# Attention rounds of two steps with three score buffers, value and job banks that swap, and later w_down loads

## The edit

Scores get a third buffer, so they may run three steps ahead of exp's release; the jobs and the values share the bank pair OJ, a block's values in one half and its jobs in the other, swapped at each block. TensorE's order becomes rounds of two steps: two scores, one job whole, two values. Values use products over all 128 rows instead of two of 64 rows, and VectorE copies one bank instead of adding two. ScalarE takes a product's eviction four steps after it instead of two, and there are four P tiles instead of five. The last three gate tiles stay in SBUF as first tiles of the product pass, and 7 of 12 w_down loads go to the tail.

```diff
-    return (r // 12 + 1) * 128 + 2 + 42 * (u // 4) + 8 * (u % 4)
+    return (r // 12 + 1) * 128 + (2, 40, 80)[u // 4] + 8 * (u % 4)
...
-    return task_step(4 * u + 3) + 8
+    return task_step(4 * u + 3) + 12
...
+UG_AT = []
+for j_ in range(NUG):
+    n_ = 18 + 28 * j_ // 10 if j_ < 96 else 306 + 4 * (j_ - 96)
+    n_ = max(n_ + n_ % 2, UG_AT[-1] + 2 if UG_AT else 0)
+    while n_ in JOB_AT or n_ % 16 == 14:
+        n_ += 2
+    UG_AT.append(n_)
+    JOB_AT[n_] = (1, j_)
...
-    return 17 + 3 * j if j < 96 else 305 + 4 * (j - 96)
...
+    return UG_AT[j]
...
-NPB = 5
+NPB = 4
+NWDA = 5
+HOLD = 0
...
-    return max(n + 1, 16 * b + 3 + j // 2) if b else n + 1
+    return max(n - n % 2, 16 * b + HOLD) if b else n - n % 2
...
-
-    if j < 96:
-        return j % 5, j // 5
-    k = (j - 96) % 3
-    return k, (96 - k + 4) // 5 + (j - 96) // 3
+    return j % 6 if j < 96 else (j - 96) % 4
...
-    P = [carve(oP + k * 2048, BF16, 1024) for k in range(3)] + [carve(oEX + 2048 + k * 2048, BF16, 1024) for k in range(2)]
+    P = [carve(oP + k * 2048, BF16, 1024) for k in range(3)] + [carve(oEX + 2048, BF16, 1024)]
...
-    SC = [ps("SC0"), ps("SC1")]
-    OO, JJ = ps("OO"), ps("JJ")
-    OLO, OHI = OO[:, 0:512], OO[:, 512:1024]
-    J0, J1 = JJ[:, 0:512], JJ[:, 512:1024]
+    SC = [ps("SC0"), ps("SC1"), ps("SC2")]
+    OJ = ps("OJ")
+    HALF = [OJ[:, 0:512], OJ[:, 512:1024]]
...
-    DOWN = [SC[0], SC[1]]
-    OUTP = [JJ, OO]
+    DOWN = [SC[0], OJ]
+    OUTP = [SC[1], SC[2]]
...
-    pe_ug, a_ev, d_um, st_ev = sm("pe_ug"), sm("a_ev"), sm("d_um"), smr("st_ev", 5)
+    pe_ug, a_ev, d_um, st_ev = sm("pe_ug"), sm("a_ev"), sm("d_um"), smr("st_ev", 6)
...
+    def t1_tile(t):
+        return (t + NP - 3) % NP
+
+    def t1_buf(t):
+        return G[t] if t < 3 else TB[t % 4]
...
+    def job_bank(n):
+        return HALF[(n // 16 + 1) % 2]
...
-        return J0 if q < NFT and q % 2 == 0 else J1
+        return SC[2][:, (q % 2) * 512:(q % 2) * 512 + 512] if q < NFT else job_bank(task_step(q))
...
@@ -846,9 +873,11 @@
             if n == 0:
                 PE.wait_ge(a_xt, 32)
                 PE.wait_ge(a_v, 64)
...
-            sc, kk, qd = SC[n % 2], KK[p % 2], QD[b % 3]
+            if n == 2:
+                PE.wait_ge(a_kb, NFT)
+            if n >= 3:
+                PE.wait_ge(a_exp, n - 2)
...
                     else:
                         PE.wait_ge(ld_vt[p % 2], 32 * (p // 2))
-                if b >= 1:
-                    PE.wait_ge(d_t, b)
-                else:
-                    PE.wait_ge(d_nr, NFT // 4)
+                if last_job(16 * b) >= 0:
+                    pe_wait_job(last_job(16 * b))
+                if b >= 2:
+                    PE.wait_ge(d_t, b - 1)
             PE.wait_ge(a_exp, n + 1)
             vt, pt = VT[p % 2], P[n % NPB]
             for u, ch in enumerate(kt(s)):
-                for r, acc in ((0, OLO), (64, OHI)):
-                    mm = PE.matmul(acc, vt[r:r + 64, ch, 64 * hd:64 * hd + 128], pt[r:r + 64, u * 512:(u + 1) * 512],
-                                   start=(s == 0 and u == 0), stop=(s == 15 and u == 1), tile_position=(r, 0))
+                mm = PE.matmul(HALF[b % 2], vt[:, ch, 64 * hd:64 * hd + 128], pt[:, u * 512:(u + 1) * 512],
+                               start=(s == 0 and u == 0), stop=(s == 15 and u == 1))
             mm.then_inc(pe_pv, 1)
...
-
-        for n in range(-1, NSTEP + 1):
-            if n + 1 < NSTEP:
-                scores(n + 1)
-            if n in STEP_UGH and STEP_UGH[n] >= 96:
-                product(STEP_UGH[n], 1)
-            if n - 2 in STEP_TASK:
-                pe_proj(STEP_TASK[n - 2], 1)
-            if n in STEP_NORM:
-                pe_norm(STEP_NORM[n])
+            mm.then_inc(pe_ug, 1)
...
+        def job(n):
+            kind, i = JOB_AT[n]
+            k = JOB_NO[kind, i]
+            if k == 0:
+                PE.wait_ge(d_nr, NFT // 4)
+            if last_job(n - n % 16) == k - 1:
+                PE.wait_ge(d_t, n // 16)
+            else:
+                pe_wait_job(k - 1)
+            if kind == 0:
+                pe_norm(i)
+            elif kind == 1:
+                product(i)
+            else:
+                pe_proj(i)
+
+        for n in range(-2, NSTEP, 2):
+            for m in (n + 2, n + 3):
+                if m < NSTEP:
+                    scores(m)
+            if n in JOB_AT:
+                job(n)
             for m in VALUES_AT.get(n, ()):
                 values(m)
-            if n in STEP_UG:
-                product(STEP_UG[n], 0)
-                if STEP_UG[n] < 96:
-                    product(STEP_UG[n], 1)
-            if n in STEP_TASK:
-                pe_proj(STEP_TASK[n], 0)
...
-            if n - 2 in STEP_UGH:
-                evac(STEP_UGH[n - 2])
+            if n - 4 in STEP_UG:
+                evac(STEP_UG[n - 4])
...
                 if n >= NPB:
                     AC.wait_ge(pe_pv, n - NPB + 1)
-                AC.activation(P[n % NPB], SC[n % 2], AF.Exp, bias=nbias[:, h % 4:h % 4 + 1],
+                AC.activation(P[n % NPB], SC[n % 3], AF.Exp, bias=nbias[:, h % 4:h % 4 + 1],
                               scale=0.125).then_inc(a_exp, 1)
...
-            dv_step(DV.tensor_copy(TO[b % 3], OLO))
-            DV.tensor_tensor(TO[b % 3], OHI, TO[b % 3], ALU.add).then_inc(d_t, 1)
+            DV.tensor_copy(TO[b % 3], HALF[b % 2]).then_inc(d_t, 1)
...
-            for b in block_at(n, 18):
+            for b in block_at(n, 17):
                 block_out(b)
...
-            if n - 2 in STEP_NORM:
-                dv_nred(STEP_NORM[n - 2])
...
         def t1_store(t):
+            if t >= NP - 3:
+                return
...
+            if t >= 3:
+                SY.dma_start(TB[k], tile(t1_scr, t1_tile(t))).then_inc(ld_tb[k], 16)
+            SY.dma_start(UB[k], tile(ug_scr[1], t1_tile(t))).then_inc(ld_ub[k], 16)
...
-        def wd_load(k):
-            if k == 0:
-                SY.wait_ge(pe_kq, NTASK)
-                SY.wait_ge(st_wd, 16 * 24)
-                SY.dma_start(WO, wo_d).then_inc(ld_wo, 16)
-            SY.dma_start(WD[:, 2 * k:2 * k + 2, :], wd_scr[2 * k:2 * k + 2].rearrange("c p h -> p c h")).then_inc(ld_wd, 16)
+            m, e0 = t1_tile(t) // 2, 8 * (t1_tile(t) % 2)
+            SY.dma_start(t2_scr[e0:e0 + 8, :, m, :].rearrange("e p k -> p e k"),
+                         t1_buf(t).rearrange("p (e k) -> p e k", k=128)).then_inc(st_t2[k], 16)
 
...
+            if n == 960:
+                SY.wait_ge(pe_kq, NTASK)
...
+            k, r = divmod(n - 1010, 8)
+            if r == 0 and 0 <= k < NWDA:
+                if k == 0:
+                    SY.wait_ge(st_wd, 16 * 24)
+                sp_wd_load(k)
...
         for i in range(3, NLEAD):
             sp_o_load(i)
-            if i in (5, 6):
-                xr_load(i - 5)
+            if NWDA + i - 3 < 12:
+                sp_wd_load(NWDA + i - 3)
+            if i in (10, 11):
+                xr_load(i - 10)
```

More of the change, by code:

```diff
@@ L70, in task_step, with last_job @@
     u = r % 12
-    return (r // 12 + 1) * 128 + 2 + 42 * (u // 4) + 8 * (u % 4)
+    return (r // 12 + 1) * 128 + (2, 40, 80)[u // 4] + 8 * (u % 4)
 STEP_TASK = dict((task_step(q), q) for q in range(NFT, NTASK))
 def norm_step(u):
-    return task_step(4 * u + 3) + 8
+    return task_step(4 * u + 3) + 12
 STEP_NORM = dict((norm_step(u), u) for u in range(NFT // 4, NTASK // 4))
+JOB_AT = dict((n, (2, q)) for n, q in STEP_TASK.items())
+JOB_AT.update((n, (0, u)) for n, u in STEP_NORM.items())
+UG_AT = []
[6 more added lines that the diff above has]
+    JOB_AT[n_] = (1, j_)
+JOBS = [JOB_AT[n] for n in sorted(JOB_AT)]
+JOB_NO = dict((job, k) for k, job in enumerate(JOBS))
 def ug_step(j):
-    return 17 + 3 * j if j < 96 else 305 + 4 * (j - 96)
-def ug_half(j):
-    return ug_step(j) + (0 if j < 96 else 2)
+    return UG_AT[j]
 STEP_UG = dict((ug_step(j), j) for j in range(NUG))
-STEP_UGH = dict((ug_half(j), j) for j in range(NUG))
+def last_job(n):
+    return sum(1 for m in JOB_AT if m < n) - 1
 def pa_step(t):
@@ L171, in ev_slot @@
 def ev_slot(j):
-    if j < 96:
-        return j % 5, j // 5
-    k = (j - 96) % 3
-    return k, (96 - k + 4) // 5 + (j - 96) // 3
+    return j % 6 if j < 96 else (j - 96) % 4
 def ev_uses(k, j):
-    return sum(1 for i in range(j) if ev_slot(i)[0] == k)
+    return sum(1 for i in range(j) if ev_slot(i) == k)
 def before(steps, n):
@@ L260, in build_core @@
     OB = [carve(oOB + k * 1024, BF16, 512) for k in range(2)]
-    EV = [carve(oEV + k * 2048, F32, 512) for k in range(3)] + [carve(oGQ, F32, 512), carve(oSQ, F32, 512)]
+    EV = [carve(o, F32, 512) for o in (oEV, oEV + 2048, oEV + 4096, oEX + 4096, oGQ, oSQ)]
     G = [carve(oG + k * 4096, F32, 1024) for k in range(3)]
@@ L446, in sp_wd_store, with tb_uses @@
                      WDO).then_inc(st_wd, 16)
+    def t1_tile(t):
+        return (t + NP - 3) % NP
+    def t1_buf(t):
+        return G[t] if t < 3 else TB[t % 4]
+    def tb_uses(t):
```

(141 more changed lines are left out.)

## The program it belongs to

```python
def _L0_attn_ref(x, Wq, bq, Wk, bk, Wv, bv, Wo, bo):    # 16 heads of 64, rope on q and k
    ...
    scores = jnp.einsum('bhqd,bhkd->bhqk', q, k) * scale
    attn = jax.nn.softmax(scores, axis=-1)
    out = jnp.einsum('bhqk,bhkd->bhqd', attn, v)
    ...
    return out @ Wo.T + bo
def _L0_ffn_ref(x, w_gate, w_up, w_down):               # act_qdq: one scale from the largest |x|
    x = act_qdq(x)
    up = act_qdq(x @ lpbq_dequant(w_up).T)
    gate = act_qdq(x @ lpbq_dequant(w_gate).T)
    sig = fixed_qdq_u16(jax.nn.sigmoid(gate))
    gate = act_qdq(gate * sig)
    o = act_qdq(gate * up)
    return o @ lpbq_dequant(w_down).T
xn = _layernorm(x, axis=-1)
s = _L0_attn_ref(xn, ...)
g = _silu(_L0_ffn_ref(xn, ...))
x = x + s * g          # x is (4, 4096, 1024), the inner width is 3072
```

## Baseline

| what | us |
|---|---|
| median of 3 runs | 2145.91 (2145.03 to 2147.26) |
| the profiled execution | 2146.6 |
| its span on the slowest core | 2145.5 |
| PE (TensorE) busy | 1744.0 (81%) |
| ACT (ScalarE) busy | 1368.2 (64%) |
| DVE (VectorE) busy | 1302.4 (61%) |
| POOL (GpSimd) busy | 897.8 (42%) |

### One profiled run, no edit

One profiled execution on the slowest core, in us unless ns is written; L12 is line 12 of the kernel. 1 busy time (PEld: TensorE's weight loads), 2 busy tenths in 40 slices (PEclk: granted clock), 3 DMA queues, 4 the chain that ended last, 5 costly groups with the idle time before them and its releaser, 6 DMA issues.

```text
span 2145.5 us, 39462 instructions; the slowest of 8 cores (2116.7 to 2145.5 us)
## 1 busy us (share of the span) xinstructions
PE 1744.0 (81%) x10514; PEld 679.0 (32%) x10688; DVE 1302.4 (61%) x1781; ACT 1368.2 (64%) x1507; POOL 897.8 (42%) x728
## 2 busy tenths in 40 slices
PE   5888768889898889779878998977746656769998
PEld 2444323333333322222223332323212222224443
DVE  6567665555546556877877877756554645524454
ACT  3344557777777778678768887997747766730011
POOL 3676422345655564565655655644333400010000
PEclk9999989999999999899989999999978988889999
DMA  5445344554545468888987777658888999944554
GB/s 148 128 123 152 86 94 117 126 146 128 145 127 158 136 147 180 187 165 188 183 203 192 203 191 191 182 146 232 212 210 185 215 257 224 234 131 113 194 221 167
DMA packets 280886, 363.12 MB, mean 169 GB/s; under 512 B 115936, under 2 KB 193760, under 8 KB 278496
## 3 DMA queue, kind: packets, MB, share of 16 engines
q1 hardware_dynamic: 255536, 349.01, 62.6%
q10 hardware_dynamic: 25136, 11.58, 3.3%
HBM read 211.33 MB, written 136.45 MB: 162 GB/s over the span
## 4 chain that ended last, share of the span: by engine, by line
PE 39%; DMA 18%; DVE 10%; issue 10%; POOL 8%; SPq 7%; ACT 7%; ACTq 1%; DVEq 0%; POOLq 0%
PE JJ L891 11%; PE SC L1326 8%; PE OO L875 8%; DMA arena<-arena 6%; ACT arena L964 5%; PE SC L852 4%; PE JJ L482 4%; DMA arena<-ug_scr 3%; DMA rr_scr<-rc 3%; SPq L514 3%; POOL arena L521 2%; DMA t_scr<-arena 2%; PE JJ L1342 1%; DVE arena L1040 1%; PE SC L720 1%
## 5 line engine op out<-in xcount | busy, mean ns | idle before, releaser
L964 ACT ACTIVATE arena<-SC,nbias 128x1024 bf16<-128x1024 f32 x1024 | 1078.4, 1120 | 217.0 <-PE SC L854 185.2
L875 PE MATMUL OO<-arena 64*128 64x512 bf16 x4096 | 637.3, 400 | 62.0 <-DVE arena L980 61.3
L852 PE MATMUL SC<-arena 64*128 64x512 bf16 x1024 | 401.6, 394 | 193.9 <-ACT arena L964 184.1
L854 PE MATMUL SC<-arena 64*128 64x512 bf16 x1024 | 406.5, 399 | 0.0
L891 PE MATMUL JJ<-arena 128*128 128x512 bf16 x1438 | 371.0, 388 | 20.4 <-issue 9.4
L875 PEld LDWEIGHTS OO<-arena 64*128 64x128 bf16 x4096 | 203.5, 98 | 286.2 <-issue 183.4
L852 PEld LDWEIGHTS SC<-arena 64*128 64x128 bf16 x1024 | 97.7, 96 | 510.4 <-issue 470.9
L521 POOL TENSOR_TENSOR arena<-arena 128x512 bf16<-128x512 bf16 x96 | 116.7, 1216 | 298.5 <-DMA arena<-arena 293.3
L989 DVE TENSOR_REDUCE ugm<-arena 128x1 f32<-128x512 f32 x192 | 130.2, 678 | 177.0 <-ACT arena L925 176.8
L482 PE MATMUL JJ<-arena 128*128 128x512 bf16 x729 | 195.3, 395 | 17.2 <-ACT arena L670 11.6
L502 POOL TENSOR_TENSOR arena<-arena 128x512 bf16<-128x512 bf16 x96 | 107.4, 1119 | 243.0 <-ACT arena L494 227.5
(11 more groups left out here) (110 smaller groups left out, 1931.8 us busy)
## 6 DMA issues: line engine op xcount, KB each, us to landing
ug_scr<-arena SPq DMA_DIRECT2D x192, 256.0 KB, 5.6
arena<-ug_scr SPq DMA_DIRECT2D x96, 512.0 KB, 8.6
t_scr<-arena SPq DMA_DIRECT2D x96, 512.0 KB, 10.3
arena<-wug SPq DMA_DIRECT2D x48, 512.0 KB, 6.6
arena<-t_scr SPq DMA_DIRECT2D x48, 512.0 KB, 9.4
arena<-t_scr SPq DMA_DIRECT2D x16, 1536.0 KB, 8.5
arena<-tab SPq DMA_DIRECT2D x56, 256.0 KB, 5.0
arena<-arena SPq DMA_DIRECT2D x384, 32.0 KB, 3.2
```

What stands on the lines that cost most here:

```text
L852: PE.matmul(sc[:, 0:512], kk[0:64, hd, s * 128:(s + 1) * 128], qd[0:64, :], start=True, stop=True, tile_position=(0, 0))
L854: PE.matmul(sc[:, 512:1024], kk[64:128, hd, s * 128:(s + 1) * 128], qd[64:128, :], start=True, stop=True, tile_position=(64, 0)).then_inc( ...
L875: mm = PE.matmul(acc, vt[r:r + 64, ch, 64 * hd:64 * hd + 128], pt[r:r + 64, u * 512:(u + 1) * 512], start=(s == 0 and u == 0), stop=(s == ...
L964: AC.activation(P[n % NPB], SC[n % 2], AF.Exp, bias=nbias[:, h % 4:h % 4 + 1], scale=0.125).then_inc(a_exp, 1)
```

## Expected

Early, TensorE and ScalarE stand in turn for lack of score buffers; in the middle both are busy, with DMA at 0.85; late, DMA is full. Gains of about 30, 60 and 60 sum to 150 us: 2000 us, range 1935 to 2085.

## On the chip

Run time went down by 3.8%.

The kernel takes 2066.63 us (median of 4 runs, 2064.12 to 2075.3) against 2146.59 us for the kernel before in the same comparison: a ratio of 0.962 (95% interval 0.958 to 0.967), 80 us faster. Disturbed runs are left out of every ratio here. The profiled execution took 2065.98 us, with a span of 2064.9 us on core 2.

What follows compares the result with a forecast made beforehand.

Steps and rivals of the forecast that it cites:

- Early: Stretch with a product in every third step: 21 idle of 220 us, over twice that stretch, less 15, gives about 30 us.
- the third score buffer: Early steps: three score buffers, with evictions asked for two steps later, remove most of the ping-pong between TensorE and ScalarE.
- Middle: Middle stretch: some 100 us of TensorE idle over 700 us, of which 60 comes back because DMA nears its limit.
- Late: Late stretch, DMA full: 60 of TensorE's 127 us of waits for exp, the copy and the norm come back.
- the DMA term: Late: three product tiles kept and w_down later take some 9 MB out of the full DMA stretch, 38 us at 237 GB/s.
- The way to a slower kernel: First job of some 36 middle and late blocks pays a 5.3 us copy wait: 190 us lost, 2186 us; slower given 0.09.
- the early charge of 15 us: Early: 15 us subtracted from the gain because a block's first job now waits for the copy just made.

## Review

### Why the prediction was right in sign and too large in size

The measured outcome, 80 us faster, has two main causes. In steps 16 to 320 the change saves 39 us, because ScalarE no longer stands before its evictions (102.6 us before, 18.2 after) and TensorE runs nearly full. This needs the eviction to be asked for four steps after its product: put back to two in the new order, that stretch took 590 us instead of 468, and the kernel 2285.85. In steps 704 to 1023 the change saves 38 us, because 8 MB of DMA left the product pass: with three product tiles sent through DRAM again, the w_down loads at their old place and everything else kept, that stretch took 468.8 us, as the 469.1 of before. The middle, steps 320 to 704, gave only 9 of the 60 us forecast.

**The forecast of 2000 us (1935 to 2085) named the right side and held the time, but its gain of 146 us was nearly twice the 80 measured.** By stretch it had 30, 60 and 60 us; 39, 9 and 38 came. The measured time fell inside the range because the range was 150 us wide, not because the sum was right.

**Early: right in the binding wait, low in size, and too much credit to the third score buffer.** The forecast was that each engine stood in turn because two score buffers could not carry exp over a product. ScalarE's wait before evictions did go, from 46.1 to 1.7 us between 480 and 700 us. But with scores waiting as for two buffers, 23 of the 39 us stayed; the third buffer is worth 16 here and 12 and 16 in the other stretches. In the new order the place of the eviction in ScalarE's list decides. With it two steps behind its product, ScalarE stood 212 us before evictions in a stretch of 590, and none before exp, with three buffers there. That fits what the Trainium skill says in "PSUM — Partial Sum Buffer", section "Engine vs sequencer instructions": ScalarE and VectorE queues are strict FIFO; this trace agrees, exp with its scores ready stood behind an eviction that was not (TensorE meanwhile waited 93.6 us for exp to free a score buffer). How the 23 us split between the rounds, the late eviction and the new places of the products was not tried: the old order with late evictions was not run. TensorE's own work is no part of them: it was busy 440.5 us in these steps before and 437.9 after.

**Middle: the step that failed.** The forecast took some 100 us of TensorE's idle time and let 60 of it come back. The idle time stayed (96 us in 651 before, 99 in 652 after, on the slowest core; 83 and 84 on the mean of the eight) and changed its names; the 9 us that came are less busy time. These are TensorE's waits there in the kernel before:

```profile
PE SC L852 <- ACT arena L964: 57.0, 39, 13.2
PE JJ L548 <- POOL arena L502: 22.6, 7, 6.0
...
PE JJ L891 <- ACT arena L925: 6.4, 4, 4.1
```

Waits for exp fell from 57.0 to 16.9 us and for the norm from 22.6 to 5.6, as argued. In their place jobs (the FFN's products, the projections of q and k, called tasks, and the norms, all run between the scores) wait for the job bank: 28.5 us for the eviction of the job before, 16.6 for the copy of the last block's sums, 10.4 for the norm's result. Products, tasks and norms share one bank now where products had one of their own, so whatever holds ScalarE or VectorE reaches the next job. This is read from the waits; no run gave the products a bank of their own again. Part of what holds those two engines is the gate pass and its DMA: with 45 of its 48 tile loads left out, the middle fell to 612.5 us, TensorE's wait for evictions to 11.5, and VectorE's wait for gate tiles, 3.4 us before the change and 32.4 after, was gone. TensorE's idle time fell by 30 us on the slowest cores and 18 on the mean of the eight. So this DMA holds a fifth to a third of the idle time, and even without it the stretch is 32.5 us shorter than before, not 60. What holds the rest stays open. In the kernel before, the wait for exp was not all a lack of score buffers either: some 21 of its 57 us fall into ScalarE's own waits before the tanh of the gate pass, which stands ahead of exp in its list, and most of these are for VectorE:

```profile
ACT arena L948 <- DVE arena L1035: 47.8, 19, 12.4
```

**Late: the DMA term came out, in part by luck, but the sum did not rest on it.** The term was 9 MB at the full rate of 237 GB/s, 38 us, and 37.5 us is what the tiles and loads were worth (24 for w_down, 14 by difference for the tiles). What left the stretch was 8 MB, not 9 (103 MB before, 95 after, mean of the eight cores), and its rate over the whole stretch is 220 GB/s, so two small misses cancel. The forecast instead took 60 of 127 us of TensorE's waits there, as a gain of trading banks (values and jobs swap halves at each block) and of a norm placed four steps later. Those waits stand in good part behind the DMA: VectorE waits for a tile, the copy stands behind it, and a task or a value behind the copy. Of the 161 us that TensorE waited in these steps before, 47 fall directly into VectorE's waits for a tile or for the sums that the reciprocal takes (rc); that others follow from them is argued. That the DMA sets the stretch is shown by its time, which follows its bytes: 219 to 221 GB/s before, after, and with the loads or the loads and tiles put back. The trade itself is worth 11 us (values made to wait for the copy again: 442.0 us), for the copy's wait moved to the tasks, 46.8 us before and 33.9 after. The parts overlap: the DMA alone takes back all 38, the third buffer 16, the trade 11. With the DMA as before, buffer, trade and order together gained nothing in this stretch (468.8 us). The w_down loads cost little where they went: the tail is 3 us longer.

**The way to a slower kernel did not come.** It was that the first job of some 36 blocks would wait 5.3 us each for the copy, 190 us. In the middle and late those waits are 50.5 us on the slowest core (16.6 and 33.9), and the early charge of 15 us stands against 24.8 us (21.7 and 3.1), most of it one wait of 15.4 us that the old kernel had too, on its values (13.4).

### What to carry to other kernels

Before a wait between two in-order engines is put down to too few buffers, look at what stands ahead of the late instruction in its own engine's list: in the new order an eviction asked for two steps sooner cost 122 us early, a third score buffer less 16. Where DMA sets a stretch, price a change there by its bytes over the stretch's own rate, and do not add the waits that stand behind that DMA a second time. Where two kinds of work are put on one bank, look whether a wait that is removed on one comes back on the other.

### What the runs showed of the hardware that was not expected

Bytes taken out of a stretch that DMA sets came back one for one in time. Steps 704 to 1023 moved 103 MB before, 95 after, and 103 with the tiles and the w_down loads put back (mean of the eight cores); they took 469.1, 431.3 and 468.8 us, 220 GB/s each time. The DMA share was 0.87 to 0.89 over these steps, so a stretch can follow its bytes without being full in every window. The Trainium skill, "DMA: Bandwidth & Descriptors", section "Issuing engines are not separate DMA queues", says that DMAs started by different engines run on the same 16 DMA engines and interleave. No run here shows it: with w_down put back, VectorE's wait for the tile loads, issued by SyncE, grew from 114.2 to 140.3 us (mean of the eight cores), and that for the small rc loads, issued by ScalarE, did not grow (32.8 and 28.1).

Four products of 64 rows in place of two of 128 were not dearer in themselves: before, the scores and values of a step came 0.65 us apart when nothing waited, and over the same 304 early steps TensorE was busy 440.5 us with the one and 437.9 with the other.
